# Running turns 46 and 47 step by step, fetching the last column's rows by single-row copies, and splitting the last turn 256 and 168 columns

**Trace summary.** How to read it: one execution, slowest core, us unless ns; L and a number is a source line. 1 busy time by engine, 2 the same in 40 slices (tenths; PEclk the granted TensorE clock), 3 DMA queues, 4 the chain that set the end, 5 groups by cost and what they waited for, 6 DMA issues and landing times. The chain is left out here.

```text
span 766.3 us, 8772 instructions
## 1 busy us (share of the span) xinstructions
PE 379.0 (49%) x1218; PEld 227.9 (30%) x1218; DVE 564.2 (74%) x1208; ACT 387.2 (51%) x885; POOL 564.5 (74%) x610
## 2 busy tenths in 40 slices
PE   1555656665565554556666655855333333333310
PEld 0233333333333332333333333443222222222200
DVE  2898899989999999888999897676455545554440
ACT  1454455544455454445554445488655566556610
POOL 7777777777777777777777777537777777777774
PEclk9888788878888888887888788975555555555555
DMA  6255555555555555555555544312111111111000
GB/s 177 62 174 143 172 169 170 170 166 166 165 147 162 168 160 166 157 169 171 170 169 168 165 139 112 95 44 68 53 46 54 53 53 46 53 53 53 28 23 13
DMA packets 48908, 89.95 MB, mean 117 GB/s; under 512 B 14803, under 2 KB 22021, under 8 KB 48895
## 3 DMA queue, kind: packets, MB, share of 16 engines
q1 hardware_dynamic: 29736, 70.59, 28.8%
q0 software_dynamic: 18960, 19.10, 11.2%
q10 hardware_dynamic: 199, 0.13, 0.1%
HBM read 51.52 MB, written 38.41 MB: 117 GB/s over the span
## 5 line engine op out<-in xcount | busy, mean ns | idle before, releaser
L509 POOL DMA_INDIRECT ends<-in_x,gather_idx x360 | 339.7, 944 | 109.7 <-issue 109.7
L566 POOL DMA_INDIRECT out<-edge,scatter_idx x156 | 151.1, 969 | 61.2 <-issue 36.0
L830 PE MATMUL turned_ps<-ident,ends 128*128 128x128 f32 x192 | 41.8, 358 | 188.0 <-DMA ends<-in_x,gather_idx 178.9
L672 ACT ACTIVATE node_ln<-node_var,eps 128x17 f32<-128x17 f32 x46 | 14.3, 310 | 159.8 <-DVE node_var L1082 159.8
L830 PEld LDWEIGHTS turned_ps<-ident,ends 128*128 128x128 f32 x192 | 27.5, 179 | 198.0 <-issue 155.6
L1116 DVE SCALAR_TENSOR_TENSOR row_ps<-node_y,row_ps 128x448 f32<-128x448 f32 x138 | 74.5, 540 | 12.2
L847 PE MATMUL var_ps<-ends_sq,mean_of 128*128 128x512 f32 x96 | 78.1, 910 | 1.2 <-ACT ends_sq L664 1.2
L1125 DVE TENSOR_TENSOR node_y<-row_ps,nodes 128x448 f32<-128x448 f32 x138 | 73.5, 532 | 3.2
L954 PE MATMUL turned_ps<-ident,ends_t 128*128 128x128 f32 x194 | 53.5, 430 | 45.1 <-ACT ends_t L747 39.7
L852 PE MATMUL pre_ps<-edge_t,wt_edge 128*128 128x256 f32 x192 | 74.8, 531 | 0.8 <-ACT pre L649 0.8
L1272 DVE COPY scatter_idx<-run_idx 128x4 int32 (+1 forms) x48 | 8.3, 172 | 89.2 <-DMA out<-edge,scatter_idx 89.2
(11 more groups left out here) (189 smaller groups left out, 795.7 us busy)
## 6 DMA issues: line engine op xcount, KB each, us to landing
nodes<-in_x SPq DMA_DIRECT2D x45, 544.0 KB
out<-node_y SPq DMA_DIRECT2D x45, 544.0 KB, 3.1
y_keep<-keep_t SPq DMA_DIRECT2D x48, 128.0 KB, 2.3
nodes<-y_keep SPq DMA_DIRECT2D x48, 128.0 KB, 2.6
ends<-in_x,gather_idx POOLq DMA_INDIRECT x360, 2.7
edge<-in_edge_attr SPq DMA_DIRECT2D x48, 88.0 KB
out<-edge,scatter_idx POOLq DMA_INDIRECT x195, 2.2
edge<-in_edge_attr SPq DMA_DIRECT2D x49, 40.0 KB
```

The costliest lines, as they stand in the source:

```text
L509: pool.indirect_dma_start(out=ends[0:rows, t.j, tile, side, :], out_offset=None, in_=x, in_offset=bass.IndirectOffsetOnAxis(ap=index, axis=0),
L566: pool.indirect_dma_start(out=out, out_offset=index, in_=value[:, t.j, tile, :], in_offset=None).then_inc(scattered[t.j], 16)
L830: last = nc.tensor.transpose(turned_ps[b][:, tile * P:(tile + 1) * P], ends[:, t.j, tile].rearrange("p s d -> p (s d)"), ident[:])
```

**Old kernel.**

| What | us |
|---|---|
| median of three runs (766.42 to 767.56) | 766.8 |
| the profiled execution's own time | 768.05 |
| its span in the profile | 766.3 |
| VectorE busy | 564.2 |
| GpSimd busy | 564.5 |
| TensorE busy | 379.0 |
| ScalarE busy | 387.2 |
| 360 gathers of the looped and later turns, mean of one | 0.944 |
| 156 scatter-adds in the loop, mean of one | 0.969 |

**Reference program.**

```python
h = jnp.maximum(_layernorm(x, axis=-1), 0.0)
z = jnp.concatenate([h[dst], h[src], edge_attr_64], axis=1)        # 25000 x 192
signal = jax.nn.softplus(_batchnorm(z @ W_core.T + b_core, gamma_core, beta_core))
gate = jax.nn.sigmoid(_batchnorm(z @ W_filter.T + b_filter, gamma_filter, beta_filter))
out = x + h + jax.ops.segment_sum(gate * signal, dst, num_segments=100000)
```

**Modification.** Three parts.

1. Turns 46 and 47 leave the loops' common order one turn earlier, and their steps get an order of their own on TensorE and ScalarE; VectorE, no longer ScalarE, copies turn 47's product out of PSUM.
2. The 40 edges of the last column are no longer gathered by GpSimd. In each of the 40 looped turns the sync engine reads two row numbers from SBUF into registers and issues two copies of one row (256 bytes) within device memory into `column_rows`; ahead of turn 48 one DMA loads these 40 pairs into `ends`.
3. Turn 48 is split into 256 columns (two tiles) and 168 (one tile and the 40 edges), instead of 384 and 40.

```diff
-    FIRST = (G - 1) * P
+    KEPT = (G - 1) * P
+    FIRST = (G - 2) * P
+    WIDTH = P + LONG
...
+            def move_edge(t):
+                if isinstance(t.i, int):
+                    return
+                edge_at = bass.ds(t.linear(RING, RING * t.shift + t.j - RING), 1)
+                _, rows = nc.values_load_multi_w_load_instructions(
+                    column_idx[0:1, edge_at, :].rearrange("o e s -> o (e s)"), engines=[mybir.EngineType.SP], min_val=0,
+                    max_val=N - 1, skip_runtime_bounds_check_because="each is the row of a node")
+                for side, row in enumerate(rows):
+                    sp.dma_start(column_rows[edge_at, side * D:(side + 1) * D], x[bass.ds(row, 1), :]).then_inc(
+                        column_moved, 16)
...
                 loads(t)
+                move_edge(t)
+                if t.is_number(2):
+                    sp.wait_ge(column_listed, 2 * 16)
...
+            run_turns(sp, turn, LOOPED, TURNS - 1)
+            sp.wait_ge(column_moved, 16 * 2 * LONG)
+            wait_turn(sp, turned, Turn(sp, 0, TURNS - 1).back(RING))
+            sp.dma_start(ends[0:LONG, 0, G - 1].rearrange("p s d -> p (s d)"), column_rows[:]).then_inc(column_loaded, 16)
...
# GpSimd
-                    for tile in range(G):
+                    for tile in range(G - 1 if t.is_number(TURNS - 1) else G):
...
# ScalarE
-            run_turns(act, turn, LOOPED, LATE)
+            run_turns(act, turn, LOOPED, LATE - 1)
...
-            root_ends(late.back(1))
-            keep_pre(late.back(2))
-            keep_pre(late.back(1))
-            copy_turned(late)
...
+            near = late.back(1)
+            root_ends(near.back(1))
+            keep_pre(near.back(2))
+            copy_turned(near)
+            square_ends(near)
+            keep_pre(near.back(1))
+            root_ends(near)
+            copy_edges(late)
+            keep_pre(near)
+            copy_edges(last)
+            copy_ends(late)
             square_ends(late)
             root_ends(late)
...
# TensorE
-            run_turns(pe, turn, LOOPED, LATE)
-            late, last = Turn(pe, 0, LATE), Turn(pe, 0, LATE + 1)
-            variance(late.back(1))
-            product(late.back(2))
-            product(late.back(1))
-            turn_edges(late)
-            turn_ends(late)
-            turn_edges(last)
-            centre(late)
...
+            run_turns(pe, turn, LOOPED, LATE - 1)
...
+            near = late.back(1)
+            variance(near.back(1))
+            product(near.back(2))
+            turn_edges(near)
+            product_edges(near.back(1))
+            wait_turn(pe, ln_ready, near.back(1))
+            stay_busy(var_ps, 8)
+            turn_ends(near)
+            centre(near)
+            product_nodes(near.back(1))
+            variance(near)
+            turn_edges(late)
+            product(near)
+            turn_edges(last)
...
+            product_edges(late)
...
+            wait_turn(pe, ln_ready, near)
+            stay_busy(var_ps, 8)
+            turn_ends(late)
+            centre(late)
+            variance(late)
...
-            pe.wait_ge(gathered[last.j], last.count(16 * 2 * G) - 2 * 16)
-            for tile in range(G - 1):
+            pe.wait_ge(gathered[last.j], last.count(16 * 2 * G) - 4 * 16)
+            for tile in range(G - 2):
...
-            wait_turn(pe, ln_ready, last)
-            stay_busy(var_ps, 2)
...
# VectorE
+            wait_turn(dve, multiplied, late)
+            late_pre = pre[:, late.at(G * P):late.at(G * P) + G * P]
+            V.tensor_scalar(late_pre, pre_ps[:], bias[:], None, ALU.add).then_inc(pre_copied, 1)
...
-            V.tensor_tensor(keep_t[:, b, first], turned_ps[b][0:D, first], ends_h[0:D, b, first], ALU.add).then_inc(
-                y_kept, 1)
+            V.tensor_tensor(keep_t[:, b, first], turned_ps[b][0:D, first], ends_h[0:D, b, first], ALU.add)
+            dve.wait_ge(end_rstd, 1)
+            V.scalar_tensor_tensor(ends_h[:, b, end], end_centred_ps[:, 0:WIDTH], 0.0, ends_rstd[:, b, end], ALU.max,
+                                   ALU.mult).then_inc(end_h, 1)
             wait_turn(dve, multiplied, last)
             V.bn_stats(last_stats[:, 0, :], first_pre_ps[:, first]).then_inc(counted, 1)
+            dve.wait_ge(end_h, 1)
+            V.tensor_tensor(keep_t[:, b, FIRST:KEPT], end_turned_ps[0:D, 0:P], ends_h[0:D, b, FIRST:KEPT], ALU.add).then_inc(
+                y_kept, 1)
```

More of the change, by code:

```diff
@@ L185, in gnn_layer @@
         ends = sb("ends", [P, RING, G, 2, D])
+        column_idx = sb("column_idx", [1, LONG, 2], I32)
         edge = sb("edge", [P, RING, G, D])
@@ L227, in banks @@
             return [ctx.enter_context(nc.psum_tensor(f"{name}{b}", shape, F32)) for b in range(2)]
+        column_rows = nc.dram_tensor("column_rows", [LONG, 2 * D], F32).ap()
         y_keep = nc.dram_tensor("y_keep", [D, TURNS * G * P], F32).ap()
@@ L301, in gnn_layer @@
         end_gathered = sem("end_gathered")
+        column_listed = sem("column_listed")
+        column_moved = sem("column_moved")
+        column_loaded = sem("column_loaded")
         end_turned = sem("end_turned")
@@ L357, in gnn_layer @@
         LATE = TURNS - 2
-        CONST_LOADED = 16 * (6 + 6 + 2 + 2)
+        assert LOOPED // RING * RING - RING == LONG
+        CONST_LOADED = 16 * (6 + 6 + 2 + 1)
         IDX_LOADED = 16 * 2
@@ L400, in store_kept @@
                 wait_turn(sp, y_kept, t)
-                edges = FIRST if t.is_number(TURNS - 1) else G * P
+                edges = KEPT if t.is_number(TURNS - 1) else G * P
                 sp.dma_start(y_keep[:, bass.ds(t.at(G * P), edges)], keep_t[:, t.j % 2, 0:edges]).then_inc(
@@ L435, in small_loads @@
                 sp.wait_ge(ends_set, 1)
+                sp.dma_start(idx[0:LONG, 0, END:EDGE_COLS], long_rows(dst)[:, END:EDGE_COLS],
+                             allow_slow_non_contiguous=True).then_inc(const_loaded, 16)
                 for k, table in enumerate((dst, src)):
-                    sp.dma_start(idx[0:LONG, k, END:EDGE_COLS], long_rows(table)[:, END:EDGE_COLS],
-                                 allow_slow_non_contiguous=True).then_inc(const_loaded, 16)
-            run_turns(sp, turn, LOOPED, TURNS + RING - 2)
+                    sp.dma_start(column_idx[0:1, :, k], long_rows(table)[:, END:EDGE_COLS].rearrange("p o -> o p"),
+                                 allow_slow_non_contiguous=True).then_inc(column_listed, 16)
+            run_turns(sp, turn, LOOPED, TURNS - 1)
+            sp.wait_ge(column_moved, 16 * 2 * LONG)
+            wait_turn(sp, turned, Turn(sp, 0, TURNS - 1).back(RING))
+            sp.dma_start(ends[0:LONG, 0, G - 1].rearrange("p s d -> p (s d)"), column_rows[:]).then_inc(column_loaded, 16)
+            for k in range(TURNS - 1, TURNS + RING - 2):
+                turn(Turn(sp, 0, k))
             wait_turn(sp, y_ready, Turn(sp, 0, NODE_TURNS - 1), PIECES)
@@ L471, in _ @@
             nc.gpsimd.memset(next_first[:], int(BIG)).then_inc(pads_set, 1)
-            nc.gpsimd.memset(pre[:, (TURNS - 1) * G * P + FIRST + LONG:], 0.0).then_inc(pads_set, 1)
+            nc.gpsimd.memset(pre[:, (TURNS - 1) * G * P + FIRST + WIDTH:], 0.0).then_inc(pads_set, 1)
             nc.gpsimd.memset(real[:], 0.0).then_inc(mean_cleared, 1)
@@ L504, in gather @@
                 def gather(tile, side):
-                    landed = end_gathered if t.is_number(TURNS - 1) and tile == G - 1 else gathered[t.j]
+                    landed = end_gathered if t.is_number(TURNS - 1) and tile == G - 2 else gathered[t.j]
                     at = t.j * G + tile
-                    rows = LONG if landed is end_gathered else P
-                    index = idx[:, side, at:at + 1] if early else gather_idx[0:rows, t.j, side, tile:tile + 1]
+                    index = idx[:, side, at:at + 1] if early else gather_idx[:, t.j, side, tile:tile + 1]
                     pool.indirect_dma_start(
-                        out=ends[0:rows, t.j, tile, side, :], out_offset=None, in_=x,
+                        out=ends[:, t.j, tile, side, :], out_offset=None, in_=x,
                         in_offset=bass.IndirectOffsetOnAxis(ap=index, axis=0),
@@ L619, in _, with copy_edges, copy_ends @@
             nc.scalar.activation(rest_c[0:REST, 4:5], rest_c[0:REST, 3:4], ACT.Exp, scale=-0.5).then_inc(rest_rstd, 1)
+            def copy_edges(t):
+                wait_turn(act, multiplied, t.back(RING))
+                wait_turn(act, edge_turned, t)
+                nc.scalar.copy(edge_t[:, t.j].rearrange("c k p -> c (k p)"), edge_ps[:, 0:G * P // 2]).then_inc(edge_copied, 1)
+            def copy_ends(t):
+                wait_turn(act, centred, t.back(2))
+                wait_turn(act, turned, t)
+                nc.scalar.copy(ends_t[:, t.j % 2, :], turned_ps[t.j % 2][:]).then_inc(ends_copied, 1)
             def copy_turned(t):
@@ L623, in copy_turned @@
                     return
[L624 to L632, removed]
```

(75 more changed lines are left out.)

**Estimate beforehand.** Gathers until 492.8 us and scatter-adds from 507.55 were taken as bounding; savings between count one for one. Backlog 2.0 and split 2.4, less perhaps 0.5 contention, were summed to about 3.5 off 766.8: 763.3 us, range 761.8 to 766.2.

**Outcome.** The kernel now needs 0.69% more time.

The changed kernel takes 772.22 us (median of six runs, 770.99 to 774.01); the kernel before, run beside it, 766.86 us (766.42 to 767.76). The ratio is 1.0069, 95% interval 1.0058 to 1.0080: slower by 5.4 us, where 3.5 us less had been forecast. The profiled execution of the changed kernel took 772.85 us, with a span of 771.1 us.

A forecast was written before the change was run, and what follows sets the result against it.

The forecast's parts named there:

- this 2.0 us of backlog: Before turn 48's transposes on TensorE: rows there near 492.0 us, transposed at 493.98; this wait was to go.
- the sum: Over the 15 us between gathers and scatter-adds: all terms together were to take about 3.5 us off 766.8.
- a lower granted clock: On TensorE, in the gap between gathers and scatter-adds: would only eat the gain; 512-column products took 1.91 instead of 1.02 us.
- The term for the split: Turn 48, transposes to aggregate, nine steps in series over 7.5 us: 168 columns instead of 384 estimated 2.4 us less.
- VectorE as the bound: Before the aggregate: VectorE takes turn 47's product not before about 491.2 us and ends near 497.5, four before 501.49.
- the rival that was named as the strongest: In the 40 looped turns: copies hold node loads back, 0.15 us per turn, ending at 769.3 us; slower overall given 0.07.
- moves the end one for one: Between last gather and first scatter-add: time saved in these 15 us was to move the kernel's end equally.

**Why the prediction was wrong.**

**The main cause.** The change makes the kernel slower (772.22 us against 766.86) because its new order of turns 46 and 47 puts other work ahead of their transposes on TensorE: a wait of 2.76 us for ScalarE's copy of turn 44's product, and runs of fill products that took 3.56 and 1.95 us. Turn 46's transposes come at 481.89 us instead of 474.54, turn 47's at 493.81 instead of 488.01, turn 48's at 498.76 instead of 493.98, and from there the 4.7 us reach the end of the span. The new order alone, put into the kernel before, made it 0.85% slower (774.02 us against 767.38); taken out of the changed kernel alone, with the copies and the split kept, it left 767.74 us against 768.44 for the kernel before. That it is TensorE's part of the order shows in a variant of the changed kernel in which only TensorE's program was edited, with the transposes moved ahead and the fills left out: 768.41 us against 768.44.

**The step that failed: "The change lets those steps run as they come, so this 2.0 us of backlog should go".** Turn 48's transposes had come 2.0 us after their rows were there, behind work of turns 46 and 47, and these 2.0 us were to be gained. The prediction did not say what would stand ahead of those turns' transposes in the new program. TensorE does its products in the order of its program. In the new program, turn 45's edge product precedes turn 46's transposes, and it waits for a copy that ScalarE does after the node roots, which wait for VectorE until 475.10. In the old one the transposes came first and only waited for their gather. The backlog did not go, it grew: turn 48's first part needed the rows of the fourth gather, which starts at 486.86, so they were there near 489.5 (2.6 us after the start, an estimate from turn 46's gather and transposes in the kernel before); they were transposed at 498.76, 9.3 us later. Nor did the rest of the new order win anything back: with the transposes of turns 46 and 47 moved ahead and the fills left out, turn 47's centring product came at 490.08 us (489.58 before the change), and the kernel took as long as before. The Trainium skill, page "TensorE: Matmul & The Clock Gate", section "Step-by-step: what each phase is for", says that only weight loads are pulled ahead and that "The MATMULs themselves stay in program order". The trace agrees: rows that were there near 474.5 were transposed at 481.89, behind products that waited.

**The fills were left out of the sum.** The two runs of eight were in the diff, and the prediction gave them no price, though seven such fills in the kernel before took 1.83 us. With the transposes moved back ahead and the fills kept, the kernel took 770.60 us against 768.44 (0.24% slower); with the fills gone as well, 768.41. With the fills left out and the order kept, it took 771.82 us, 0.45% slower. By these medians the fills cost about 0.2% and the place of the transposes about 0.4%. The traces divide it otherwise: in the one traced execution without the fills, the fastest of four (768.63 us), the statistics of all edges were aggregated 4.1 us earlier than in the changed kernel and 0.6 us later than in the kernel before. So both take part, and their shares stay open.

**The clock.** The prediction named a lower granted clock only as something that would eat the gain. In the changed kernel TensorE was granted 0.58 from 478 to 482 us, after four microseconds with 1.24 us of work, and the first run of fills fell into that stretch: 3.56 us for what took 1.95 us at 492. The kernel before had a low stretch as well, 0.50 from 474 to 478 us, so the clock alone does not explain the loss. (The prediction set 1.91 us against 1.02 for turn 45; these belong to two different products. The variance product took 1.91 us, against 1.10 at full clock in the next turn, turn 44's node product 1.84, against 1.02.) The same page of the Trainium skill, section "What's actually happening", has a gate that sets the rate by how busy the engine has recently been, with two levels. The trace agrees here: 0.50 after an idle 5.64 us in the kernel before, 1.00 after four busy microseconds in the changed one. Where the transposes were ahead and the fills out, the lower clock cost turn 45's edge product and turn 46's centring product about 1.7 us together (1.97 and 1.92 us instead of 1.13 and 1.10), less than the 3.56 us of the first run of fills.

**The term for the split was mis-sized.** 2.4 us were expected from leaving 168 columns at the end instead of 384, on the ground that nine steps in series each get shorter. From turn 48's first transposes to the aggregate the changed kernel needs 7.45 us, the kernel before 7.51. With the copies and the split alone, the old order restored, it was 7.19. The shorter steps are real (a centring product of 168 columns took 0.52 us, of 384 columns 0.91), but they do not start when their rows are there: with the old order restored, the rows for the 168 columns were there near 492.8 us and were transposed at 495.77. As the program and the rows read, they wait for turn 47's product and for a PSUM bank that turn 47 still holds (until 495.17), and two chains with a copy, a square, a logarithm, an exponential and a product each take turns on the same engines. No run tried either of these apart.

**VectorE as the bound was wrong.** It was to be the limit near 497.5 us. It was to take turn 47's product from about 491.2 us on and took it at 501.75; before that it stood idle for 6.75 us, until turn 47 could be normalised. The chain ran over TensorE and ScalarE.

**What held.** The copies did not stretch the looped turns: the last gather that both kernels make starts at 489.35 us (489.44 before), and the remainder rows are written 2.53 us earlier, the time of the two gathers that are gone. So the rival that was named as the strongest, copies that make each looped turn 0.15 us longer, did not act. From the aggregate of the statistics to the first scatter-add it is 6.05 us (6.06 before), and the 4.71 us at the first scatter-add are the 4.8 us of the span: a microsecond between the phases moves the end one for one. It moved it the other way.

**What to carry to other kernels.**

When a diff reorders one engine's program, write the new order down next to the old one and ask of each instruction on the path what now stands ahead of it and what that waits for, on the other engines too; an instruction whose data are there starts no earlier than the slowest wait ahead of it allows. Products that only keep TensorE busy are cheap in a gap that is there anyway, but delay ready work that stands behind them: without the 3.56 us of fills turn 46's transposes came 2.71 us earlier. When the last piece of a chain is made smaller, its gain counts only from the moment at which it can start.

**What the runs showed of the hardware.**

The 80 single-row copies of 256 bytes each occupied the sync engine's queue for a median of 546 ns at issue, longer than the loads of far more bytes (nodes, 544 KB: 0.36 us in the same trace). How the length of an issue comes about no run here shows. In turns of 10 us this passed unnoticed: the gathers kept their pace of 1.25 us.

The sixteen passes of eight fill products took 1.95 us at a granted clock of 1.00 and 3.56 to 3.62 us where 0.50 to 0.58 was granted. Four runs of one kernel, the one without fills, spread over 4.2 us (768.63 to 772.84), where 25 runs of the kernel before on the same chip spread over 3.2 us (766.31 to 769.49); what differs between those executions was not seen, as only the first has a trace.
